# Longer unrolled expert tiles, block-by-block products, and paired heads in a transformer layer with routed experts

### Which function is being tuned?

```python
h = rmsnorm(layernorm(x), norm_w)
q, k, v = h @ Wq, h @ Wk, h @ Wv                      # 16 heads of 8
A = causal(features(q @ Wqf) @ features(k @ Wkf).T)   # 1 + s + s*s/2
lin = A @ v / (A.sum(-1, keepdims=True) + EPS_LIN)
win = softmax(where(allowed, q @ k.T * scale, -inf)) @ v   # window of 64
x = x + layernorm(x) + concat([lin, win]) @ Wout
x2 = layernorm(x)                                     # 4096 tokens
probs = softmax(x2 @ gate_W)
rw, sel = top_k(probs, 2)
rw = rw / rw.sum(-1, keepdims=True)
# experts 0 to 3
mlp_out = gelu(x2 @ mlp_W1 + b1) @ mlp_W2 + b2        # 128 -> 512 -> 128
# experts 4 to 7
def _rswaf(x, grid):
    t = tanh((x[..., None] - grid) * INV_DENOM)
    return 1.0 - t * t
z = _rswaf(layernorm(x2, g0, b0), grid) @ kan_sl_W0 + kan_sl_b0        # 128*8 -> 256
kan_out = _rswaf(layernorm(z, g1, b1), grid) @ kan_sl_W1 + kan_sl_b1   # 256*8 -> 128
out = x + x2 + sum(rw * expert(x2))
```

### Which lines change?

The loop body holds 12 tiles of each kind in place of 4. The products of an expert tile go block by block (all basis functions of one block of 128 tokens, then the next block), and the guards of blocks that a tile lacks skip only these blocks. The 16 basis functions of the second spline layer have a buffer each. POOL gathers spline rows at the head of its turn; PE's second MLP layer moves ahead of the transposes of the gathered spline rows. Ahead of the loop, the first spline layer goes before the second MLP layer. In the attention, two head groups share a bank of `pv`: an even group writes its 8 values and the sum to columns 0 to 15 of a strip and zeros to 16 to 31, an odd one adds its own in 16 to 31. So a sequence has 4 copies to `y_sb` in place of 8, and 2 steps Y in place of 4.

```diff
-ENTRIES = TILES + 4
+UNROLL = 12
+TURNS = -(-TILES // UNROLL)
+ENTRIES = UNROLL * TURNS + 4
...
-M M L -h2norm P L +hT -h2T M L -logit L +q L +k mT Y L L -store P L -choose W W W +u +v -rank P
--total W +stacks +residual W -gapexp W W P W Y W W -weights +xload P W W W W Y W W P -scatter P
+M M L -h2norm P L +hT -h2T M L -logit L +q L +k mT L L -store P L -choose W W W +u +v -rank P
+-total W +stacks +residual W -gapexp W W P W Y W W -weights +xload P W W W W W W P -scatter P
...
-        vaug = sb("vaug", [P, 2, NT, H, 16])
+        vaug = sb("vaug", [P, 2, NT, H // 2, 48])
...
-        basis = [space[2 + z].rearrange("p (r n) -> p r n", r=G) for z in range(2)]
+        basis = [[space[2][:, TS * g:TS * (g + 1)] for g in range(G)],
+                 [space[3][:, TS * g:TS * (g + 1)] for g in range(G)]
+                 + [space[7][:, TS * (4 + g):TS * (5 + g)] for g in range(4)]
+                 + [vaug[:].rearrange("p u t a c -> p (u t a c)")[:, TS * (4 + g):TS * (5 + g)] for g in range(2)]
+                 + [y_sb[:, g, :] for g in range(2)]]
...
+        def head(n, j):
+
+            return 2 * HG * (n % NHG // 2) + 2 * j + n % 2
...
-            with pool.Fori(0, TILES // RECS) as i:
-                with pool.If(i * RECS < n_kind[2]):
-                    for u in range(RECS):
-                        k = i * RECS + u
+            with pool.Fori(0, TURNS) as i:
+                with pool.If(i * UNROLL < n_kind[2]):
+                    for u in range(UNROLL):
+                        k = i * UNROLL + u
+                        with pool.If(k + 3 < n_kind[1]):
+                            gather(1, i, u + 3)
                         with pool.If(k + 1 < n_kind[1]):
                             hidden_coefficients(i, u + 1)
                         with pool.If(k + 1 < n_kind[0]):
                             scatter_add(0, i, u + 1)
-                        with pool.If(k + 3 < n_kind[1]):
-                            gather(1, i, u + 3)
+                        with pool.If(k + 4 < n_kind[0]):
+                            gather(0, i, u + 4)
...
-                for g in steps:
+                for g in range(STEPS[z]):
                     dve.wait_ge(k_sig[z], tile_no(k, STEPS[z], g + 1))
-                    dve.wait_ge(k_mm[z], tile_no(k, STEPS[z], g + 1 - G))
+                    if g == 0:
+                        dve.wait_ge(k_mm[z], tile_no(k, back=1))
...
-                            basis_functions(1, i, u, range(0, G))
+                            basis_functions(1, i, u)
                         with dve.If(k + 1 < n_kind[1]):
                             hidden_stats(i, u + 1)
-                        with dve.If(k < n_kind[1]):
-                            basis_functions(1, i, u, range(G, G + 2))
-                        with dve.If(k + 1 < n_kind[1]):
                             hidden_norm(i, u + 1)
...
-                                    mm = pe.matmul(pv[32 * j:32 * j + 16, n % 2, q0:q0 + w],
-                                                   vaug[:, p, c, HG * (n % NHG) + j, :], src[:, j, :],
-                                                   start=(c == 0 and x_ == 0), stop=(c == NT - 1),
+                                    mm = pe.matmul(pv[32 * j:32 * (j + 1), n // 2 % 2, q0:q0 + w],
+                                                   vaug[:, p, c, head(n, j) // 2, 16 * (n % 2):16 * (n % 2) + 32],
+                                                   src[:, j, :], start=(n % 2 == 0 and c == 0 and x_ == 0), stop=(c == NT - 1),
...
-            def for_blocks(blocks, products):
-
-                with pe.If(blocks < 3):
+            def for_blocks(blocks, products, done):
+
+                with pe.If(blocks > 3):
+                    products(3)
+                with pe.If(blocks > 2):
                     products(2)
-                with pe.If(blocks > 2):
-                    with pe.If(blocks < 4):
-                        products(3)
-                    with pe.If(blocks > 3):
-                        products(4)
+                products(0)
+                products(1).then_inc(done, 1)
...
-                def products(n):
+                def products(q):
                     for g in range(2 * G):
                         pe.wait_ge(k_bas[1], tile_no(k, 2 * G, g + 1))
-                        for q in range(n):
-                            mm = pe.matmul(pv[:, 1, P * q:P * (q + 1)], basis[1][:, g % G, P * q:P * (q + 1)],
-                                           kw[u % 2][:, 2048 + D * g:2048 + D * (g + 1)], start=False, stop=True,
-                                           skip_group_check=True)
-                        mm.then_inc(k_mm[1], 1)
...
                         with pe.If(k + 1 < n_kind[1]):
                             kan_first(i, u + 1)
+                        with pe.If(k + 1 < n_kind[0]):
+                            mlp_second(i, u + 1)
                         with pe.If(k + 2 < n_kind[1]):
                             rows_transposed(1, i, u + 2)
-                        with pe.If(k + 1 < n_kind[0]):
-                            mlp_second(i, u + 1)
```

More of the change, by code:

```diff
@@ L78, in batch_steps @@
               "P": iter([("pv", n, 0, u) for n in range(2 * NHG)]),
-              "Y": iter([("ytr", n, 0, u) for n in range(3)])}
+              "Y": iter([("ytr", 0, 0, u)])}
     steps = [("begin", 0, 0, u)]
@@ L90, in batch_steps @@
     return steps
-TAIL = [("ytr", 3)] + [(step, 0) for step in (
+TAIL = [("ytr", 1)] + [(step, 0) for step in (
     "ycT", "out", "coef2", "h2norm", "store", "h2T", "logit", "choose", "gapexp", "rank", "total", "weights",
@@ L164, in transformer_kernel @@
         Pb = sb("Pb", [P, 2, 5120])
[L165 to L166 removed]
+        y_sb = sb("y_sb", [P, 2, T])
+        rz2 = sb("rz", [P, 2, 64])
         ycat = sb("ycat", [P, NT, 2, D])
@@ L355, in use_no @@
         def use_no(buffers, i, u, per):
-            return i * (RECS // buffers * per) + (u // buffers + 1) * per
+            return i * (UNROLL // buffers * per) + (u // buffers + 1) * per
         W_DMAS = 6
@@ L559, in _ @@
                     load_records(kind, 0, u, True)
-            with sp.Fori(0, TILES // RECS) as i:
-                with sp.If(i * RECS < n_kind[2]):
-                    for u in range(RECS):
-                        k = i * RECS + u
+            with sp.Fori(0, TURNS) as i:
+                with sp.If(i * UNROLL < n_kind[2]):
+                    for u in range(UNROLL):
+                        k = i * UNROLL + u
                         with sp.If(k < n_kind[1]):
@@ L728, in gather @@
                 pool.wait_ge(rec_sem[u % RECS], use_no(RECS, i, u, 16))
-                pool.wait_ge(xT_sem, tile_no(i * RECS + u, back=n))
+                pool.wait_ge(xT_sem, tile_no(i * UNROLL + u, back=n))
                 pool.sem_inc(pool_at, 1)
@@ L764, in _ @@
                     gather(kind, 0, u)
+            with pool.If(n_kind[1] > 2):
+                gather(1, 0, 2)
+            with pool.If(n_kind[1] > 0):
+                hidden_coefficients(0, 0)
             with pool.If(n_kind[0] > 0):
                 scatter_add(0, 0, 0)
[L767 to L771, removed]
-                end_of_add(0, 0, 0)
-            with pool.Fori(0, TILES // RECS) as i:
-                with pool.If(i * RECS < n_kind[2]):
-                    for u in range(RECS):
-                        k = i * RECS + u
+                end_of_add(0, 0, 0)
+            with pool.Fori(0, TURNS) as i:
+                with pool.If(i * UNROLL < n_kind[2]):
+                    for u in range(UNROLL):
+                        k = i * UNROLL + u
+                        with pool.If(k + 3 < n_kind[1]):
+                            gather(1, i, u + 3)
                         with pool.If(k + 1 < n_kind[1]):
@@ L816, in front @@
                     act.wait_ge(ones_column, 1)
-                    act.activation(vaug[:, u, :, :, 0:DH], src[:, 0, :].rearrange(
-                        "p (t h d) -> p t h d", t=NT, h=H), ACT.Copy).then_inc(freed[job % SLOTS], 1)
+                    act.activation(v_halves(vaug[:, u])[:, :, :, 0:DH], src[:, 0, :].rearrange(
+                        "p (a m d) -> p a m d", m=2, d=DH), ACT.Copy).then_inc(freed[job % SLOTS], 1)
             for s in FRONT:
@@ L863, in batches @@
                             ACT.Exp).then_inc(freed[job % SLOTS], 1)
-                    if s == "pv" and n % 2 == 1:
+                    if s == "pv" and n % 4 == 3:
                         act.wait_ge(pv_done, batch_no(b, 8, LEAD + n + 1))
-                        act.activation(y_sb[:, (n // 2) % 2, 1, :], pv[:, 1, :], ACT.Copy
+                        act.activation(y_sb[:, 1, :], pv[:, 1, :], ACT.Copy
                                        ).then_inc(y_out[1], 1)
@@ L894, in hidden, with sigmoids @@
                                    bias=mprm[:, u % RECS, f:f + 1]).then_inc(m_g, 1)
-            def sigmoids(z, i, u):
-                k = i * RECS + u
+            def sigmoids(z, i, u, steps):
```

(79 more changed lines are left out.)

111 lines of the change are left out of this document (56 added, 55 removed).

### Where does the old version spend its time?

How to read it: one execution, slowest core, us unless ns; L and a number is a source line. 1 busy time by engine, 2 the same in 40 slices (tenths; PEclk the granted TensorE clock), 3 DMA queues, 4 the chain that set the end, 5 groups by cost and what they waited for, 6 DMA issues and landing times.

```text
span 1022.4 us, 23639 instructions
## 1 busy us (share of the span) xinstructions
PE 828.3 (81%) x8106; PEld 638.0 (62%) x8107; DVE 516.2 (50%) x2113; ACT 558.9 (55%) x746; POOL 509.3 (50%) x649
## 2 busy tenths in 40 slices
PE   3798989979989898988921969989879898969870
PEld 1566666756757676666620748768768596857670
DVE  6726546365564736546340255364554664662340
ACT  7566656646666665656500373573744845835330
POOL 6322536244363624534244743764865857862451
PEclk9899999999999999999965979999999999989995
DMA  4120120401204040120112831541533515522123
GB/s 106 53 67 25 56 67 1 122 2 61 63 13 111 2 121 2 46 78 3 33 31 43 218 108 17 133 120 40 132 78 80 134 31 132 133 39 54 13 29 96
DMA packets 91094, 68.76 MB, mean 67 GB/s; under 512 B 42892, under 2 KB 83274, under 8 KB 89034
## 3 DMA queue, kind: packets, MB, share of 16 engines
q1 hardware_dynamic: 74010, 55.10, 18.5%
q0 software_dynamic: 16912, 11.35, 7.8%
HBM read 46.86 MB, written 21.37 MB: 67 GB/s over the span
## 4 chain that ended last, share of the span: by engine, by line
PE 58%; issue 11%; DVE 9%; POOL 8%; ACT 7%; DMA 2%; another core or an unknown queue 1%; DVEq 1%; SPq 1%; ACTq 0%; POOLq 0%
PE ring L1581 12%; PE pv L1437 8%; PE pv L1608 5%; PE ring L1400 4%; DVE masked L1038 4%; PE ring L1562 4%; PE ring L1404 4%; PE ring L1548 3%; ACT stack L913 2%; PE ring L1448 2%; PE ring L1359 2%; ACT Pb L843 2%; PE ring L1388 2%; PE ring L1328 2%; PE ring L1468 1%
## 5 line engine op out<-in xcount | busy, mean ns | idle before, releaser
L1240 DVE SCALAR_TENSOR_TENSOR stack<-stack 128x512 f32<-128x512 f32 x240 | 157.4, 689 | 129.3 <-ACT stack L913 74.4
L742 POOL DMA_INDIRECT acc_d<-stack,srec x84 | 167.5, 1994 | 100.5 <-DVE stack L1229 65.5
L913 ACT ACTIVATE stack<-ring,kprm 128x512 f32<-128x512 f32 x160 | 111.1, 793 | 135.9 <-DVE stack L1240 135.1
L1038 DVE CUSTOM_DVE_ANT_0 masked<-ring,mask_max 128x192 bf16<-128x192 f32 (+1 forms) x512 | 141.3, 337 | 65.2 <-PE ring L1359 50.5
L1608 PE MATMUL pv<-stack 128*128 128x128 f32 x1120 | 131.5, 279 | 16.3 <-issue 13.4
L1608 PEld LDWEIGHTS pv<-stack 128*128 128x128 f32 x1120 | 128.4, 194 | 20.1 <-issue 16.1
L685 POOL TENSOR_SCALAR_AFFINE_SELECT Pb<-Pb 128x1024 f32<-128x1024 f32 x64 | 69.0, 1094 | 131.7 <-ACT Pb L843 131.5
L849 ACT ACTIVATE Pb<-ring 128x768 f32<-128x768 f32 x128 | 101.3, 812 | 60.6 <-PE ring L1388 57.1
L1581 PE MATMUL ring<-stack 128*128 128x256 f32 x560 | 125.2, 384 | 1.7 <-DVE stack L1240 1.6
L710 POOL DMA_INDIRECT slot_d<-rec,pos x64 | 62.3, 973 | 120.1 <-DVE pos L1137 103.0
L1581 PEld LDWEIGHTS ring<-stack 128*128 128x128 f32 x560 | 106.7, 192 | 21.0 <-issue 4.5
(11 more groups left out here) (211 smaller groups left out, 1205.2 us busy)
## 6 DMA issues: line engine op xcount, KB each, us to landing
stack<-L_ffn_kan_sl_W SPq DMA_DIRECT2D x20, 1024.0 KB
stack<-hl_d SPq DMA_DIRECT2D x24, 256.0 KB
Pb<-L_ffn_mlp_W SPq DMA_DIRECT2D x22, 256.0 KB, 2.8
stack<-hl_d SPq DMA_DIRECT2D x24, 128.0 KB
hl_d<-hi SPq DMA_DIRECT2D x7, 384.0 KB, 3.1
hl_d<-lo SPq DMA_DIRECT2D x7, 384.0 KB, 3.6
xb<-L_attn_x SPq DMA_DIRECT2D x9, 256.0 KB, 4.6
acc_d<-res SPq DMA_DIRECT2D x8, 256.0 KB, 2.4
```

The costliest lines, as they stand in the source:

```text
L742: pool.indirect_dma_start(acc_d, bass.IndirectOffsetOnAxis(ap=srec[:, kind, u % RECS, q, 0:1], axis=0), src[:, u % 2, q, :], None, compute ...
L913: act.activation(sig[z][:, g % SIGS, :], src, ACT.Sigmoid, bias=bias, scale=scale).then_inc(k_sig[z], 1)
L1038: red = dve.tensor_tensor_reduce(masked[:, (NT * n + c) % SLOTS, hh, k0:WQ], slot(job)[:, hh // 2, WQ * (hh % 2) + k0:WQ * (hh % 2 + 1)], ...
L1240: dve.scalar_tensor_tensor(basis[z][:, g % G, :], s_, -1.0, s_, ALU.add, ALU.mult).then_inc(k_bas[z], 1)
```

### How fast was the old version?

| what | value |
|---|---|
| time, median of 3 runs | 1023.76 us (1023.64 to 1025.48) |
| the profiled execution, its time and span | 1024.22 us, 1022.4 us |
| busy PE, ACT, DVE, POOL | 828.3, 558.9, 516.2, 509.3 us |
| PE busy in 100 to 200 us, 200 to 300 us, 300 to 400 us | 92.01, 88.22, 91.67 us |
| PE busy in 520 to 540, 540 to 560, 560 to 580, 580 to 600 us | 3.45, 2.01, 17.65, 10.53 us |
| PE busy in 600 to 650, 650 to 700, 700 to 750 us | 46.76, 44.81, 42.56 us |
| PE busy in 750 to 800, 800 to 850, 850 to 900 us | 42.28, 47.52, 45.68 us |
| PE busy in 900 to 950, 950 to 1022 us | 36.70, 39.35 us |
| mean granted TensorE clock | 0.932 of full speed |

### Did it help?

New time over old: 0.954, so faster.

The changed kernel takes 976.68 us (median of 10 runs, 971.05 to 984.37), the kernel before 1024.1 us (10 runs, 1016.73 to 1032.26): 47.4 us less, a ratio of 0.954 with a 95% interval of 0.950 to 0.958.

A forecast was written before the change was run, and what follows sets the result against it. The prediction took PE to bound both the attention and the expert tiles. Its terms, 12 + 15 + 12 + 6 + 10 = 55 us of gain, gave 968 us, with a range of 942 to 994 us.

The forecast's parts named there:

- Attention: Attention: half of the copied banks' transposes go, 17.4 us of PE, part lost where PE waits anyway; 12 us taken.
- The rival: Attention: the 2816 loads of values aren't hidden and grow with their columns, 74.4 us more, 1043 us; chance of slower 0.04.
- Buffers: First MLP layer: with 16 buffers ACT's sigmoids run during the first spline layer, so gelu comes earlier; 15 us back.
- 10 us more: Expert tiles: unpaced second spline layer in every tile, second MLP layer filling the hole before 600 us; some 10 us.
- Straight code: First MLP layer: 12 tiles of straight code have no third loop turn (9.26 us issue gap); 12 of 16.0 us.
- Guards: Second spline layer: full tiles no longer jump over two sets of products; 6 of 13.4 us of issue waits.
- PE bounds both parts.: Attention and expert tiles: PE is busy nearly throughout, so work taken from PE and gaps that close count.

### Why was the prediction right?

The forecast was 968 us (942 to 994), a gain of 55 us; measured were 976.68 us and 47.4 us. The direction and most of the size were right, but the sum held by terms that missed in opposite ways, so that it came this near is partly luck.

The main cause of the gain is two things of about 20 and 36 us, less a loss of about 8. The paired heads alone took the kernel from 1025.05 to 1005.1 us. The new products of the expert tiles (a buffer for each of the 16 basis functions of the second spline layer, and products block by block behind guards that a full tile passes without a jump) are worth 36.1 us: with all of the change but these the kernel took 1012.75 us. With the 16 buffers put back and the old guards left it took 991.28 us, so the buffers carry 21.5 us and the guards with the block order 14.6 us. The loss shows in the same run: 1012.75 us is 7.6 us above the paired heads alone, though it has the straight code and the new orders of POOL and PE besides. Each of these kernels ran four times, with intervals 8 to 18 us wide, so these parts are rough, and the loss isn't clear of noise (ratios 0.980 to 0.992 and 0.974 to 0.982).

- **Attention: 12 us were forecast from 17.4 us of transposes taken off PE.** Right in mechanism, too small. With the paired heads alone the last scatter of token records began at 523.0 us in place of 539.4 us, 16.4 us earlier, and the time fell by 20 us. PE was busy for 88 to 92 of 100 us there; up to that scatter its idle time hardly changed (87.5 and 86.7 us), so the transposes taken from it came off the time. The same edit halved the copies on DVE and ACT, which wasn't run alone.
- **The rival: wider loads of values could cost 74 us.** It fell. The 2816 loads went from 97 to 110 ns, and the products behind them stayed at 119.2 us against 118.4 us.
- **Buffers: 15 us from the wait for gelu and part of 10 us more.** The 16 buffers paid, with 21.5 us, but only in part on the forecast's path. That ACT was held to PE's pace is right: with 8 buffers DVE waited 60.3 us for PE's second spline layer and ACT 154.0 us for DVE; with 16 and the old guards DVE's basis functions had no such wait, and ACT's fell to 50.5 us. PE's wait for gelu fell from 13.8 to 3.8 us by that, but in the changed kernel it is 12.3 us, against 19.5 us before. Its longest piece, 9.7 us up to 600 us, wasn't a matter of the buffers: with 8 buffers and the new orders of PE and POOL it was gone too (longest 4.2 us). The 10 us for an unpaced second spline layer in every tile, with the hole before 600 us filled, had little ground beyond that wait: six of the seven full tiles took 14.50 to 14.62 us for it before the change already.
- **Straight code: 12 us for the turns of the loop.** This step failed. The loop body of 12 tiles alone left the kernel at 1026.03 us, ratio 1.0015 (0.9985 to 1.0044). At the two turns PE's waits for issue shrank from 2.53 us to nothing and from 9.26 to 3.41 us, but all such waits in the tiles only went from 34.0 to 32.8 us, since others of 1.3 to 3.3 us came in straight code, at guards that skip a copy of the products. (A wait of 3.36 us elsewhere, counted as a turn's, stands behind a tile of two blocks and stayed.) They cost more than themselves where the clock fell: behind a wait of 2.27 us that ended at 707.72 us the granted TensorE clock was at its lower level (0.50, 1.2 GHz) from 710 to 712 us, and a full second spline layer took 16.18 us. Behind a wait of 1.99 us in the kernel before the clock stayed at 1.00, and the layer took 14.55 us. Four of the seven full layers took 16.18 us with straight code alone, one before. In the changed kernel, back to 4 tiles cost 6.3 us with overlapping intervals, so there the worth of straight code is open.
- **Guards: 6 us.** Too small: 14.6 us, together with the block order, which no run parted from them. With the new guards PE shows no wait for issue of note in the tiles (0.8 us from 540 us on), with the old ones (three copies of the products, for 2, 3 and 4 blocks) and 16 buffers about 26 us. The Trainium skill says, in "Runtime: NRT & Kernel Launch", section "Instruction fetch mechanics", that instructions are fetched ahead in sequence only and that a taken branch out of the fetched window waits for a fetch. The trace agrees in part: before the change, waits of 1.2 to 2.8 us for issue stand ahead of six of the eight second spline layers of three or four blocks, and none ahead of the two of two blocks, whose copy comes first (behind one of them stands the 3.36 us); but ahead of the first spline layers of full tiles, which skip copies too, no wait shows.
- **"PE bounds both parts."** This held for the attention and for the tiles before the change. After it PE was still busy for 279.5 of the 300 us from 600 to 900 us, but from about 675 to 840 us POOL set the pace, and that is one reason why the tiles gave 29.6 us where the forecast had 43; others are the terms for straight code and for the unpaced layer. POOL's turn (two gathers, two scatters, coefficients, a landing) takes 38.9 us and one follows the other; POOL's only waits of size in it are 3.9 us for rows that DVE weights behind POOL's own coefficients and 2.9 us for the landing. PE meanwhile waits 13.7 us over the tiles for a copy on DVE that stands behind the same coefficients. The prediction priced POOL's new order at nothing. With the old order put back the turn fell to 36.9 us, POOL having gathers to issue while a scatter lands, and the time to 971.21 us, 5.5 us less (the intervals touch). So the gather at the head of the turn is a loss. It is the likely part of the 7.6 us named above; the rest of that wasn't taken apart, and PE's new order wasn't run alone. The buffers have a price here too: with them DVE makes eight basis functions in a row in place of six, and POOL's first scatter takes 6.1 us in place of 4.9 us (last section).

### What carries over to other kernels?

When an engine's waits are to be freed, write out the turn of every engine that feeds it and add it up: here part of PE's gain ended at POOL's 38.9 us. The trace before gave warning: POOL's turn from 863.23 to 900.89 us took 37.7 us, with 1.2 us of waiting for the statistics ahead of its coefficients. Unrolling the loop was worth nothing here while the guards inside it jumped over code; lay guards so that the usual case falls through first, and measure the unrolling for itself. Put a queue's independent work between a transfer's issue and the wait for its landing, not behind that wait.

### What did the runs show of the hardware?

The first of the four scatters of an MLP tile took 6.11 us, the three behind it 1.55 us each. POOL and DVE in the timeline of the changed kernel from 722 to 733 us:

```profile
724.55 4.89 DVE L1256 SCALAR_TENSOR_TENSOR stack<-stack 128x512 f32<-128x512 f32 x8
...
724.86 6.11 POOL L757 DMA_INDIRECT acc_d<-stack,srec  x1 [3.88 <-DVE stack L1244]
...
729.36 1.12 DVE L1244 TENSOR_SCALAR stack<-pv,srec 128x128 f32<-128x128 f32 x4
731.28 1.56 POOL L757 DMA_INDIRECT acc_d<-stack,srec  x1 [0.30 <-issue]
```

The scatter begins 0.3 us into a run of eight basis functions that DVE makes one after the other, every 0.61 us, and ends 1.5 us after that run (729.44 us), which is about what a scatter takes by itself. The four operations behind the run, which read PSUM, don't hold it. In the kernel before, DVE made only six in a row at that place:

```profile
907.69 3.69 DVE L1240 SCALAR_TENSOR_TENSOR stack<-stack 128x512 f32<-128x512 f32 x6
...
908.01 4.89 POOL L742 DMA_INDIRECT acc_d<-stack,srec  x1 [4.22 <-DVE stack L1229]
```

The scatter took 4.89 us there, and again ended 1.5 us after the run (911.38 us). So it is in the traces of all eight kernels: 71 scatters that started inside such a run ended 1.48 to 1.54 us after it; started 0.3 us into the run they took 4.9 us with six and 6.1 us with eight. Where the basis functions come at the pace of ACT (eight in 5.29 us from 735.26 us on, 0.66 us each), gathers and scatters beside them took 0.98 to 1.70 us. So the 4.6 us are DVE's, and they lie in the turn that sets the pace. The Trainium skill, "SBUF — State Buffer", section "SBUF: two separate sides", has VectorE and GpSimd share a port pair that one of them locks for an instruction, so that a DMA issued by GpSimd waits for its descriptors. The trace agrees in kind; that the hold lasts over six or eight VectorE instructions in a row, not one, is what this case adds. No run changed the length of DVE's run alone.
